# One-packet descriptors for the weight loads, and a LayerNorm pass moved from VectorE to GpSimd

**Profile.** The page is one execution under the profiler, slowest core; times in us unless marked ns, Lnnn a source line. Parts: engine busy times, 40 slices in busy tenths (PEclk is TensorE's granted clock), DMA queues, the critical chain, the costliest instruction groups (busy, mean ns, idle before and its releaser), DMA issues.

```text
span 3155.2 us, 40969 instructions; the slowest of 8 cores (3131.9 to 3155.2 us)
## 1 busy us (share of the span) xinstructions
PE 2448.8 (78%) x14265; PEld 1329.3 (42%) x14265; DVE 616.9 (20%) x1673; ACT 964.3 (31%) x1671; POOL 558.0 (18%) x1055
## 2 busy tenths in 40 slices
PE   3677657788754699967999778776449997899986
PEld 1232222222211377733877322221117775278752
DVE  2333333111135400020000011111460003010010
ACT  2200020799940122210222049996102221022210
POOL 0000000000000133323333320000003332333333
PEclk8698867888865699989999988887559998999999
DMA  5122213000000399979999980000009997999999
GB/s 115 67 47 42 48 67 99 22 4 4 4 2 1 112 357 354 356 266 369 361 358 354 349 287 4 4 4 3 0 1 343 357 354 253 394 339 362 352 341 346
DMA packets 161915, 591.76 MB, mean 188 GB/s; under 512 B 20920, under 2 KB 23096, under 8 KB 157368
## 3 DMA queue, kind: packets, MB, share of 16 engines
q0 software_dynamic: 151344, 552.14, 51.4%
q1 hardware_dynamic: 10376, 37.01, 3.5%
HBM read 325.23 MB, written 8.39 MB: 106 GB/s over the span
## 4 chain that ended last, share of the span: by engine, by line
PE 57%; DVE 12%; DMA 11%; ACT 11%; issue 8%; DVEq 1%; SPq 0%; POOL 0%; ACTq 0%; POOLq 0%
PE pAB L704 14%; PE pAB L695 13%; ACT arena L472 9%; DMA warena<-wd 8%; PE pCD L296 5%; PE pAB L296 4%; PE pCD L666 3%; PE pE L484 3%; PE pAB L452 3%; PE pF L484 2%; PE pAB L569 2%; DMA warena<-wu 2%; PE pE L666 2%; PE pF L666 2%; PE pT L238 2%
## 5 line engine op out<-in xcount | busy, mean ns | idle before, releaser
L704 PE MATMUL pAB<-ln_fm,warena 128*128 128x256 bf16 x4096 | 491.2, 273 | 13.2 <-DMA warena<-wu 10.1
L695 PE MATMUL pAB<-ln_fm,warena 128*128 128x256 bf16 x4096 | 491.2, 273 | 9.0 <-DMA warena<-wg 6.4
L695 PEld LDWEIGHTS pAB<-ln_fm,warena 128*128 128x128 bf16 x4096 | 398.1, 98 | 118.7 <-issue 35.0
L685 POOL DMA_DIRECT2D warena<-wg x256 | 136.3, 532 | 1733.9 <-PE pAB L695 1037.1
L704 PEld LDWEIGHTS pAB<-ln_fm,warena 128*128 128x128 bf16 x4096 | 399.8, 98 | 66.3 <-issue 19.2
L472 ACT ACTIVATE arena<-pAB,bias_s 128x512 bf16<-128x512 f32 x512 | 372.7, 728 | 47.8 <-PE pCD L459 44.6
L472 ACT ACTIVATE arena<-pCD,bias_s 128x512 bf16<-128x512 f32 x512 | 374.9, 732 | 0.0
L452 PE MATMUL pAB<-q_fm,k_fm 64*128 64x512 bf16 x512 | 218.6, 437 | 133.2 <-ACT arena L472 127.9
L711 ACT ACTIVATE gtmp<-pAB,sg_s 128x256 bf16<-128x256 f32 x256 | 121.4, 474 | 558.5 <-PE pAB L704 503.6
L719 DVE TENSOR_TENSOR arena<-gtmp,utmp 128x256 bf16<-128x256 bf16 x256 | 75.0, 293 | 1058.1 <-ACT utmp L715 1058.1
L484 PE MATMUL pE<-arena,v_tm 128*65 128x512 bf16 x512 | 229.7, 449 | 0.0
(11 more groups left out here) (118 smaller groups left out, 2045.3 us busy)
## 6 DMA issues: line engine op xcount, KB each, us to landing
warena<-wd POOLq DMA_DIRECT2D x512, 512.0 KB, 6.0
warena<-wg POOLq DMA_DIRECT2D x256, 512.0 KB, 3.8
warena<-wu POOLq DMA_DIRECT2D x256, 512.0 KB, 4.7
xstage<-x SPq DMA_DIRECT2D x16, 1024.0 KB, 4.9
warena<-wqt POOLq DMA_DIRECT2D x16, 512.0 KB, 5.2
x<-x SPq DMA_DIRECT2D x8, 1024.0 KB, 13.2
y<-x SPq DMA_DIRECT2D x8, 1024.0 KB, 5.3
warena<-wkt POOLq DMA_DIRECT2D x8, 512.0 KB, 5.1
```

What stands on the lines that cost most here:

```text
L695: ttg = P.do("t", lambda e, it=it, wb=wb, c=c: e.matmul(pA[0:128, 0:256], wgb[wb][:, c, :], ln2_fm[:, c, 0:256], start=(c == 0), stop=(c = ...
L704: ttu = P.do("t", lambda e, it=it, wb=wb, c=c: e.matmul(pB[0:128, 0:256], wub[wb][:, c, :], ln2_fm[:, c, 0:256], start=(c == 0), stop=(c = ...
```

**Old kernel.**

| quantity | value |
|---|---|
| time, median of 3 (lowest) | 3161.15 us (3157.73) |
| profiled execution: time, span of the slowest core | 3157.08 us, 3155.2 us |
| PE busy | 2448.8 us, 78% |
| VectorE, ScalarE, GpSimd busy | 616.9, 964.3, 558.0 us |
| granted TensorE clock of that core | 0.860 |
| software DMA queue: packets, MB, share of 16 engines | 151344, 552.14, 51.4% |

**Reference program.**

```python
# attention on h = layernorm(x)
q, k, v = h @ Wq.T, h @ Wk.T, h @ Wv.T             # 32 query heads, 8 key/value heads, 64 wide
a_dot = softmax(q k^T / 8) v
a_mem = elu(q) @ memory / (elu(q) @ memory_norm)
x = x + a_dot * (1 - w) + a_mem * w                # w = sigmoid(memory_weight)
# feed-forward on g = layernorm(x), 2048 -> 8192 -> 2048
fuse = silu((g @ w_gate) * s_gate) * ((g @ w_up) * s_up)
x = x + (fuse @ w_down) * s_down
```

**Change tried.** The apply of the first stage's LayerNorm is emitted for GpSimd instead of VectorE; the same operation in the second LayerNorm stays on VectorE. All DMAs of weights (V, Q, K, gate, up, down) get `single_packet=True`.

```diff
-        t_wv = P.do("g", lambda e: e.dma_start(out=wvb[:], in_=wvt_d[:].rearrange(...)), stream="wv")
+        t_wv = P.do("g", lambda e: e.dma_start(out=wvb[:], in_=wvt_d[:].rearrange(...), single_packet=True), stream="wv")
...
-                t_apply[i] = emit_ln_apply(xstage[:, sl, :], sl, tv3, eng="v")
+                t_apply[i] = emit_ln_apply(xstage[:, sl, :], sl, tv3, eng="g")
                 war_xstage[sl] = t_apply[i]
...
# the same in the loads of wqt_d[j], wkt_d[j2], wg_d[it], wu_d[it] and in both loads of wd_d
-                        out=buf[:], in_=wd_d[ic * 128:(ic + 1) * 128, :]),
+                        out=buf[:], in_=wd_d[ic * 128:(ic + 1) * 128, :],
+                        single_packet=True),
```

More of the change, by code:

```diff
@@ L178, in build_nc @@
         t_mem = P.do("g", lambda e: e.dma_start(out=mnorm[:], in_=mnorm_d[:]), stream="m")
-        t_wv = P.do("g", lambda e: e.dma_start(out=wvb[:], in_=wvt_d[:].rearrange("p (c f) -> p c f", f=512)), stream="wv")
+        t_wv = P.do("g", lambda e: e.dma_start(out=wvb[:], in_=wvt_d[:].rearrange("p (c f) -> p c f", f=512), single_packet=True), stream="wv")
         t_w1 = P.do("s", lambda e: e.activation(wcol[:, 0:1], mw_s[:], AF.Sigmoid),
@@ L345, in build_nc @@
                     t_wq[j] = P.do("g", lambda e, j=j, wb=wb: e.dma_start(
-                        out=wgb[wb][:], in_=wqt_d[j].rearrange("p (c m) -> p c m", m=128)),
+                        out=wgb[wb][:], in_=wqt_d[j].rearrange("p (c m) -> p c m", m=128),
+                single_packet=True),
                         waits=[war_wbuf[wb]], stream="wg%d" % wb)
@@ L360, in build_nc @@
                 t_wk = P.do("g", lambda e, j2=j2, wb=wb: e.dma_start(
-                    out=wgb[wb][:], in_=wkt_d[j2].rearrange("p (c m) -> p c m", m=128)),
+                    out=wgb[wb][:], in_=wkt_d[j2].rearrange("p (c m) -> p c m", m=128),
+                single_packet=True),
                     waits=[war_wbuf[wb]], stream="wg%d" % wb)
@@ L685, in build_nc @@
                     t_wg = P.do("g", lambda e, it=it, wb=wb: e.dma_start(
-                        out=wgb[wb][:], in_=wg_d[it]),
+                        out=wgb[wb][:], in_=wg_d[it], single_packet=True),
                         waits=[war_wbuf[wb]] +
@@ L690, in build_nc @@
                     t_wu = P.do("g", lambda e, it=it, wb=wb: e.dma_start(
-                        out=wub[wb][:], in_=wu_d[it]),
+                        out=wub[wb][:], in_=wu_d[it], single_packet=True),
                         waits=[war_wbuf[wb]] + wu_extra, stream="wu%d" % wb)
```

**Effect.** New time over old: 0.9932, so faster.

The changed kernel is 0.7% faster. Its median of 10 runs is 3143.67 us against 3162.61 us of the kernel before; the ratio is 0.9932 with a 95% interval of 0.992 to 0.9945, a gain of 21.5 us (17 to 25).

A forecast was written before the change was run, and what follows sets the result against it. It took VectorE to bound the LayerNorm stage, TensorE the gate and up steps, and DMAs the second down stage. 3161 - 14 (apply) - 8 (flag) = 3139 us, range 3095 to 3195 us.

The forecast's parts named there:

- The chain per tile: First LayerNorm stage: without the apply, VectorE's copies behind each V eviction start 1.26 us earlier, 18 us over fourteen tiles.
- The apply hides on GpSimd: First LayerNorm stage: the GpSimd apply hides beside over 10 us of copies and V matmuls, even three times as long.
- The head of each half: First LayerNorm stage, first tile of each half: nothing to hide the apply behind, perhaps 2 us more each.
- The packet flag: Weight DMAs: 2 to 3% gained in the second down stage, some 8 us; nearly nothing in gate and up steps.
- feared loss of queue rate: Weight queue falls from 408 to about 330 GB/s, ending near 3330 us; slower by over 2% had chance 0.15.
- The sum: Whole kernel: 14 us for the apply and 8 us for the flag off 3161 us, giving 3139 us.

**Why the prediction was right, and where its terms were not.**

**The main cause.** The gain comes from taking the LayerNorm apply of the first stage off VectorE. With that edit alone the kernel took 0.9935 of the time before (0.9915 to 0.9956); both edits together gave 0.9932. With the one-packet flag alone it took 1.0009 (0.9997 to 1.0021). The apply stood on VectorE between the eviction of one tile's V result and the copies of the next transposed tile, and TensorE waited for those copies; without it they start 1.45 us earlier in each tile.

**The chain per tile: right.** The prediction said that VectorE stands on the path behind each V eviction, and that without the apply its copies start 1.26 us earlier, 18 us over 14 tiles. The mechanism holds, and the size was too small. From the start of the eviction to the first copy of the next transposed tile, the gap that counts here, the time fell from 3.57 to 2.12 us: 1.45 us a tile, since the 0.2 us between the eviction and the apply went too. Ahead of the last tile of each half it fell by 2.0 us, from 2.61 to 0.61: no statistics follow there, so the copies waited for the apply and then for the transposes, and both are now done before the eviction. All fourteen gaps together shrank by 22 us (median of the cores: 24.4 to 13.3 in the first half, 24.1 to 13.3 in the second). With the apply placed early but left on VectorE, the second half won only 1.3 us (120.7 to 119.4, against 110.8 on GpSimd) and the kernel as a whole was slower, 1.0031, so it is VectorE's time that counts and not how early the apply is done.

**The apply hides on GpSimd: right.** It takes 2.05 us there against 1.35 us on VectorE, a factor of 1.5, and is done 9 us before TensorE needs it. With the apply done twice over, the second half still took 110.8 us. The Trainium skill, GPSIMD Engine Reference, section "Key points", says that VectorE is structurally about twice as fast in elementwise work; for this one-input pass the measured factor is 1.5, below that. On the same page the Trainium skill, section "Engine selection", holds the factor of two for two-input work and says that one-input work runs at roughly line rate; 1.5 lies between the two statements. The transposes' copies on VectorE took 220 ns on average where they overlapped the GpSimd pass and 223 ns elsewhere, so no contention between the two engines is seen.

**The head of each half: mis-sized.** The prediction charged 2 us for the first tile of each half, which has nothing to hide behind; it cost nothing. In the kernel before, the first copies of a half already wait for the statistics of the second tile, whose two ScalarE passes are 4 us of work, and the apply lies beneath them: on core 1 the first transposes of the program ran at 36.01 us, and the first copy began at 39.81, right behind those statistics. In the second half the first copy begins 5.52 us after the second tile's first ScalarE pass, with the apply on VectorE and with it on GpSimd, on all cores.

**The packet flag: mis-sized, 8 us predicted, nothing measured.** The prediction read the second down stages rightly as waiting for DMAs and the steps with gate and up as set by TensorE, and then granted the flag 2 to 3% of the queue's rate. No run shows such a gain: with the flag alone the kernel took between 0.9997 and 1.0021 of the time before. The rate is 408 GB/s with it and without, a gate and up step 4.36 us, and the packets on record are 151344 in both kernels. The profile doesn't show whether the flag changed anything inside the transfers. The Trainium skill, DMA: Bandwidth & Descriptors, section "Why small descriptors are slow (HBM only)", holds joining descriptors to be worth it only up to 256 bytes; the rows written here are 4 KB, and the runs agree, if the flag joins descriptors in that sense, which no run shows. The feared loss of queue rate, with its time near 3330 us, did not come either.

**TensorE's clock: left out.** In the tiles of the first half the mean granted clock of core 1 rose from 0.72 to 0.80, with shorter waits of TensorE between them. Little time came of that: outside the gaps, in transposes, copies and V matmuls, the first half won 1.2 us and the second lost 0.8, though its clock rose too, from 0.66 to 0.71. The projections behind the second half fell from 55.7 to 52.4 us as their clock rose from 0.79 to 0.87. The Q and K projections between the halves went the other way, 229.6 to 234.0 us, at an unchanged count of instructions.

**The sum.** 14 us for the apply and 8 for the flag made 22, and 21.5 were measured, but by other terms: 22 us in the gaps that the apply left, none from the flag, and a net loss of under 1 us in what lies outside the gaps (4.4 us lost in the Q and K projections, 3.3 won in the K projections behind the second half, 0.4 in the tiles). The range would have held either way; the agreement to a microsecond is luck.

**What to carry to other kernels.**

Where two stages alternate on one engine, find the pass that stands between the last result of one stage and the first of the next, and give it to an engine with idle time, even a slower one: what counts is the slack on the new engine (9 us here against a pass of 2 us). Before granting a transfer flag a gain, run it alone: where rows of 4 KB already stream at a steady rate, this one gave none. And before explaining 10 us, compare the stages whose instructions did not change.

**What the runs showed of the hardware that was not expected.**

One unchanged stage, the Q and K projections of the first half, took 217.6 to 242.2 us over the cores and kernels of this study, by the granted clock. Core 5 and core 0 of the changed kernel, one execution (stretch and its length in us, busy us and count of PE, PEld, DVE, ACT, POOL, then the granted clock, DMA share, GB/s):

```profile
146.10:363.76 217.66, 159.67 (x664) 64.38 (x662) 73.59 (x134) 0.20 (x2) 9.50 (x18) 0.96 0.27 44
```

```profile
147.10:384.49 237.39, 177.40 (x651) 68.83 (x662) 73.56 (x134) 0.21 (x2) 9.50 (x18) 0.86 0.25 40
```

The 64 cores profiled share thirteen lengths; the commonest (217.7, 221.3, 227.2, 231.1, 234.0, 237.4, 242.2 us) came at clocks of 0.96, 0.93, 0.90, 0.89, 0.88, 0.86 and 0.84. The projection matmuls of 128x512 take 379 ns and start 0.22 us apart at the 2.4 GHz level, 631 ns and 0.43 us apart at the 1.2 GHz level. Of the 622 on record, 37 took over 500 ns in core 5 of the changed kernel (217.7 us) and 144 in core 3 of the kernel with the apply early on VectorE (242.2 us): 107 times 0.21 us is some 22 of the 24.5 us between them. Behind each chunk TensorE pauses for the norm on VectorE (3.7 us from the start of one projection matmul to the next), and which matmuls run at the lower level differs from core to core. What picks the pattern was not settled: the early apply on VectorE drew 237.7 to 242.2 us on all eight cores, a worse draw than any core of the kernel before (217.9 to 235.0). As the time is that of the slowest core, the worst draw of eight counts, and changes of 0.3% in such a kernel can be made or lost in a stage that nobody touched.
